# A selective scan relaid as 8 heads x 4 channels x 4 states, with its softplus moved off VectorE

**Profile.** One profiled execution on the slowest core, in us unless ns is written; L12 is line 12 of the kernel. 1 busy time (PEld: TensorE's weight loads), 2 busy tenths in 40 slices (PEclk: granted clock), 3 DMA queues, 4 the chain that ended last, 5 costly groups with the idle time before them and its releaser, 6 DMA issues.

```text
span 492.6 us, 3910 instructions
## 1 busy us (share of the span) xinstructions
PE 357.4 (73%) x930; PEld 92.2 (19%) x930; DVE 412.7 (84%) x562; ACT 299.0 (61%) x404; POOL 201.0 (41%) x163
## 2 busy tenths in 40 slices
PE   1977079939559778597497596595769569568995
PEld 1422023202112112022011021111112112101221
DVE  3999999995271899989998998988998997997644
ACT  1699828988880857577468458658258226326153
POOL 0000000010100588487476575765766545754420
PEclk9989569979859798799699598779696766975878
DMA  8000000000054345555355355255554343530001
GB/s 295 23 0 0 1 0 1 0 1 0 21 127 107 97 107 150 144 143 180 121 133 173 121 135 181 75 142 151 159 135 150 93 108 92 136 81 0 11 0 21
DMA packets 23158, 44.52 MB, mean 90 GB/s; under 512 B 2720, under 2 KB 2720, under 8 KB 22880
## 3 DMA queue, kind: packets, MB, share of 16 engines
q1 hardware_dynamic: 23136, 44.28, 32.0%
HBM read 3.90 MB, written 0.52 MB: 9 GB/s over the span
## 4 chain that ended last, share of the span: by engine, by line
DVE 51%; PE 20%; ACT 14%; issue 13%; DMA 2%; DVEq 0%; SPq 0%; ACTq 0%
DVE turn L866 12%; DVE turn L859 9%; PE bank L541 8%; DVE turn L885 6%; PE bank L649 6%; DVE env L876 5%; ACT bank L1072 3%; PE bank L637 3%; DVE turn L893 3%; ACT env L997 2%; DMA ids_sb<-ids 2%; PE bank L627 2%; ACT L997 1%; DVE tie L838 1%; DVE xd L871 1%
## 5 line engine op out<-in xcount | busy, mean ns | idle before, releaser
L1156 POOL TENSOR_TENSOR env<-turn,hid 128x512 f32<-128x512 f32 x96 | 124.1, 1299 | 87.2 <-DVE turn L866 87.2
L1072 ACT ACTIVATE bank<-xd,neg_A 128x512 f32<-128x512 f32 x128 | 87.4, 688 | 115.6 <-DVE turn L866 115.4
L866 DVE TENSOR_TENSOR_SCAN turn<-bank,turn 128x512 f32<-128x512 f32 x128 | 154.6, 1209 | 0.0
L859 DVE TENSOR_TENSOR turn<-bank,hid 128x512 f32<-128x512 f32 x128 | 85.7, 670 | 20.1 <-PE bank L627 20.1
L627 PE MATMUL bank<-amps,sel_bf 96*128 96x512 bf16 x128 | 56.1, 454 | 62.4 <-DVE turn L859 62.2
L649 PE MATMUL bank<-env,amps 128*64 128x512 f32 x128 | 62.8, 651 | 29.0 <-DVE env L876 15.1
L1156 POOL TENSOR_TENSOR turn<-turn,hid 128x512 f32<-128x512 f32 x32 | 42.7, 1336 | 46.1 <-DVE turn L866 40.7
L637 PE MATMUL bank<-env,const_sb 128*32 128x512 f32 x192 | 57.9, 680 | 0.0
L541 PE MATMUL bank<-env,w_sb 128*128 128x512 f32 (+1 forms) x56 | 40.2, 815 | 12.5 <-ACT env L997 9.2
L955 ACT ACTIVATE env<-xd,neg_half 128x512 f32<-128x512 f32 x64 | 40.4, 711 | 12.6 <-PE bank L649 12.4
L1128 POOL TENSOR_TENSOR xn<-hot,first_split 64x512 f32<-64x512 f32 x4 | 5.1, 1284 | 102.1 <-ACT first_split L989 102.1
(11 more groups left out here) (148 smaller groups left out, 445.9 us busy)
## 6 DMA issues: line engine op xcount, KB each, us to landing
xd<-turn SPq DMA_DIRECT2D x128, 256.0 KB
amps<-turn SPq DMA_DIRECT2D x64, 64.0 KB, 3.1
amps<-first_rest SPq DMA_DIRECT2D x32, 64.0 KB, 3.2
ids_sb<-ids SPq DMA_DIRECT2D x1, 1024.0 KB, 8.0
pos_sb<-pos SPq DMA_DIRECT2D x1, 1024.0 KB, 12.3
w_sb<-w SPq DMA_DIRECT2D x1, 750.0 KB, 10.0
out<-env SPq DMA_DIRECT2D x4, 128.0 KB, 2.3
const_sb<-const SPq DMA_DIRECT2D x1, 491.5 KB, 3.6
```

The lines of the kernel that those rows point to most:

```text
L859: v_.tensor_tensor(drive[c % RC], dx_rep[c % 2][:, :], Bt[:, v % 2, :], ALU.mult).then_inc(s_drive, 1)
L866: v_.tensor_tensor_scan(state[c % RS], decay[c % RD][:, :], drive[c % RC], 0.0, ALU.mult, ALU.add).then_inc(s_state, 1)
L1072: act(decay[c % RD][:, :], dt_rep[c % RP], ACT.Exp, scale=neg_A[:, d, p:p + 1]).then_inc(s_decay, 1)
L1156: tt(hc[c % RH], state[c % RS], Ct[:, v % 2, :], ALU.mult).then_inc(s_hc, 1)
```

**Timings so far.**

| what | before |
| --- | --- |
| time, median of 3 runs | 495.04 us (493.86 to 495.65) |
| profiled execution, its own time / its span | 494.34 us / 492.6 us |
| VectorE (DVE) busy | 412.7 us, 84% of the span |
| TensorE (PE) busy, mean granted clock | 357.4 us, 73%, 0.82 |
| ScalarE (ACT) busy | 299.0 us, 61% |
| GpSimd (POOL) busy | 201.0 us, 41% |
| moved by DMA | 44.52 MB, mean 90 GB/s |

**Computes.**

```python
xi = silu(xi)
proj = xi @ xp_w.T + xp_b
dt = softplus(proj[..., :128] + dt_b)           # 8 heads x 16 channels
Bm = proj[..., 128:256].reshape(Bsz, L, 8, 16)  # 8 heads x 16 states
Cm = proj[..., 256:].reshape(Bsz, L, 8, 16)
A = -exp(A_log).reshape(8, 16, 16)
def step(h, t):
    dA = exp(dtt[..., None] * A)
    h = h * dA + dtt[..., None] * Bt[:, :, None, :] * xt[..., None]
    y = einsum('bhpn,bhn->bhp', h, Ct)
    return (h, y)
y = (ys + xi * D_skip) * silu(z)
return y @ out_w.T + out_b
```

**Patch.** A step now holds 8 heads x 4 channels x 4 states. dt and dt x (two buffers each) are each spread to the 128 rows by 4 DMAs a unit, one for each group of 4 channels a head; C by 4 times 4 DMAs; B by 4 matmuls with a 0/1 matrix; each is used in four steps. The three bf16 parts of dt x, their stacking and VectorE's instructions for them are gone. The softplus correction, dt and dt x move from VectorE to GpSimd, and its `1 + e - 1` to two activations on ScalarE; their slots move to 4, 5 and 6. The sum over states takes four steps at a time. The rows of weights and A are permuted on the host to match.

```diff
-RC = 6
-RP = 7
+M = N_DIM // G
+NL = N_DIM // M
+RC = 4
+RP, RQ, RW = 7, 7, 4
-LEAD_DECAY, LEAD_REP, LEAD_DX = 2, 3, 2
+LEAD_DECAY, LEAD_B, LEAD_DX = 2, 5, 2
-             (4, "C_out"), (3, "dt_log1p"), (3, "dt_out"), (4, "dtx_out"), (5, "dtx_parts"))
+             (4, "C_out"), (4, "dt_log1p"), (5, "dt_out"), (6, "dtx_out"))
 def order(s):
-    half, rest = divmod(s, 2 * PL)
-    l, side = divmod(rest, 2)
-    return 2 * half + side, l
+    return divmod(s, G)
 # sync engine
+            def spread_dt(k):
+                v, g = divmod(k, G)
+                sp_.wait_ge(S["dt"], v + 1)
...
+                if k >= RP:
+                    before, h = divmod(k - RP, G)
+                    sp_.wait_ge(s_decay, P_DIM * before + (M - 1) * G + h + 1)
+                part = dt[32 * g:32 * g + 32, v % 2, :]
+                sp_.dma_start(dt_rep[k % RP], part.unsqueeze(1).to_broadcast([32, NL, SEQ])).then_inc(s_dtrep[k % RP], 16)
+            def spread_dtx(k):
...
+                part = dtx[32 * g:32 * g + 32, v % 2, :]
+                sp_.dma_start(dx_rep[k % RQ], part.unsqueeze(1).to_broadcast([32, NL, SEQ])).then_inc(s_dxrep[k % RQ], 16)
+            def spread_C(k):
+                v, m = divmod(k, M)
+                evacuated(sp_, "C", v)
...
+                part = Ct[32 * m:32 * m + 32, v % 2, :]
+                for l in range(PL):
+                    sp_.dma_start(c_rep[k % RW][32 * l:32 * l + 32, :], part).then_inc(s_crep[k % RW], 16)
+            for v in range(UNITS):
+                k = G * v
+                for g in (0, 1):
+                    spread_dt(k + g)
+                    spread_dtx(k + g)
+                spread_C(k)
+                spread_C(k + 1)
+                for g in (2, 3):
+                    spread_dt(k + g)
+                    spread_dtx(k + g)
+                spread_C(k + 2)
+                spread_C(k + 3)
 # tensor engine
-                mm(dx_rep[c % 2][:, :], sel_bf[:, l, :], stack_hi[0:SPLITS * 32, g, :], start=True, stop=True).then_inc(s_dxrep, 1)
+            def spread_B(k):
+                v, m = divmod(k, M)
+                if m == 0:
+                    evacuated(pe, "B", v)
+                if k >= 2:
+                    pe.wait_ge(s_drive, G * (k - 1))
+                here = slice(32 * m, 32 * m + 32)
+                mm(b_rep[k % 2][:, :], sel[here, :], Bt[here, v % 2, :], start=True, stop=True,
+                   tile_position=(32 * m, 0)).then_inc(s_brep, 1)
-                pe.wait_ge(s_hc, c + 1)
-                mm(y_ps[32 * g:32 * g + 32, :], ssum[:, l, :], hc[c % RH], start=l == 0, stop=l == PL - 1,
+                if g == 0:
+                    pe.wait_ge(s_hc, c + G)
+                mm(y_ps[32 * g:32 * g + 32, :], ssum, hc[c % RH], start=m == 0, stop=m == M - 1,
 # vector engine: the softplus part goes, the drive changes operands
-                    link(v_.tensor_scalar(sp2[:, 0, :], sp[:, 0, :], 1.0, -1.0, ALU.add, ALU.add))
-                    link(v_.tensor_tensor(sp2[:, 0, :], sp2[:, 0, :], sp[:, 0, :], ALU.subtract))
...
-                    link(v_.tensor_tensor(sp2[:, 0, :], sp[:, 2, :], sp2[:, 0, :], ALU.subtract))
-                    v_.tensor_tensor(dt[:, v % 2, :], sp2[:, 0, :], sp[:, 1, :], ALU.add).then_inc(S["dt"], 1)
...
-                    v_.tensor_tensor(dtx[:, 0, :], dt[:, v % 2, :], xi[:, v % 3, :], ALU.mult).then_inc(S["dtx"], 1)
-                v_.tensor_tensor(drive[c % RC], dx_rep[c % 2][:, :], Bt[:, v % 2, :], ALU.mult).then_inc(s_drive, 1)
+                v_.tensor_tensor(drive[c % RC], b_rep[(M * v + m) % 2][:, :], dx_rep[k % RQ], ALU.mult).then_inc(s_drive, 1)
 # scalar engine
                     act(sp[:, 0, :], sp[:, 0, :], ACT.Exp, scale=-1.0).then_inc(S["sp_abs"], 1)
                     ac.wait_ge(S["sp_abs"], v + 1)
+                    act(sp2[:, 0, :], sp[:, 0, :], ACT.Identity, bias=constc("one")).then_inc(S["sp_plus"], 1)
                     act(sp[:, 2, :], sp[:, 0, :], ACT.Ln, bias=constc("one")).then_inc(S["sp_parts"], 1)
+                    ac.wait_ge(S["sp_plus"], v + 1)
+                    act(sp2[:, 0, :], sp2[:, 0, :], ACT.Identity, bias=constc("minus")).then_inc(S["sp_back"], 1)
 # GpSimd
-                    tt(rest[:, 0, :], dtx[:, 0, :], upper, ALU.subtract).then_inc(S["rest"], 1)
...
-                    tt(rest2[:, 0, :], rest[:, 0, :], upper, ALU.subtract).then_inc(S["rest2"], 1)
+                elif name == "dt_log1p":
+                    po.wait_ge(S["sp_back"], v + 1)
+                    tt(sp2[:, 0, :], sp2[:, 0, :], sp[:, 0, :], ALU.subtract).then_inc(S["sp_low"], 1)
+                elif name == "dt_out":
...
+                    tt(sp2[:, 0, :], sp[:, 2, :], sp2[:, 0, :], ALU.subtract).then_inc(S["sp_log"], 1)
+                    po.wait_ge(S["sp_log"], v + 1)
+                    tt(dt[:, v % 2, :], sp2[:, 0, :], sp[:, 1, :], ALU.add).then_inc(S["dt"], 1)
+                elif name == "dtx_out":
...
+                    tt(dtx[:, v % 2, :], dt[:, v % 2, :], xi[:, v % 3, :], ALU.mult).then_inc(S["dtx"], 1)
-                tt(hc[c % RH], state[c % RS], Ct[:, v % 2, :], ALU.mult).then_inc(s_hc, 1)
+                tt(hc[c % RH], state[c % RS], c_rep[k % RW], ALU.mult).then_inc(s_hc, 1)
```

More of the change, by code:

```diff
@@ L63 @@
 RH = 8
-LEAD_DECAY, LEAD_REP, LEAD_DX = 2, 3, 2
+LEAD_DECAY, LEAD_B, LEAD_DX = 2, 5, 2
 LAG = 3
-SUM_LAG, SUM_HOLD = 3, 5
+SUM_LAG = 3
 def columns(parts):
@@ L89 @@
 C128, C128_N = columns(
-    [("sel", PL * 128), ("ssum", PL * 32), ("tri", 128), ("place", TILES), ("eps", 1), ("one", 1), ("mean", D), ("centering", D),
+    [("sel", 128), ("ssum", 32), ("tri", 128), ("place", TILES), ("eps", 1), ("one", 1), ("minus", 1), ("mean", D), ("centering", D),
      ("eye", D), ("vocab", 1), ("batch", BATCH)])
@@ L193 @@
 SLOTS_PE = {5: range(0, 1), 8: range(1, 3), 9: range(3, 7), 11: range(7, EARLY)}
-REPLICATE_AT = 13
+SPREAD_AT = 13
 def early(slots):
@@ L226, in sum_slots @@
     slots = {}
[L227 to L232, removed]
+    for c in range(UNITS * P_DIM):
+        last = c // G * G + G - 1
+        slots.setdefault(min(last + SUM_LAG, UNITS * P_DIM), []).append(c)
     return slots
@@ L252, in side @@
             return slice(D * (b % 2), D * (b % 2) + D)
-        decay, dx_rep, y_ps, shared = bank[0:RD], bank[3:5], bank[5], bank[6:8]
+        decay, b_rep, y_ps, shared = bank[0:RD], bank[3:5], bank[5], bank[6:8]
         ids_sb = sb("ids_sb", [128, BATCH, SEQ], I32)
@@ L362, in evacuated @@
             eng.wait_ge(s_evac[FILL[product, v] % 2], FILL[product, v] // 2 + 1)
-        names = ("rstd1 xn sp_arg sp_abs sp_parts dt dtx rest rest2 gate rstd2 sc2 y1n cgelu h1c rstd3 xn3 hx "
-                 "rankbits out last_out bias sel diag yread outwc").split()
+        names = ("rstd1 xn sp_arg sp_abs sp_parts sp_plus sp_back sp_low sp_log dt dtx gate rstd2 sc2 y1n cgelu h1c rstd3 xn3 hx "
+                 "rankbits out last_out bias diag yread outwc").split()
         S = {n: sem("s_" + n) for n in names}
-        s_stack = [sem(f"s_stack{g}") for g in range(G)]
         s_outdma = [sem("s_outdma0"), sem("s_outdma1")]
         s_dtrep = [sem(f"s_dtrep{i}") for i in range(RP)]
-        s_dxrep = sem("s_dxrep")
+        s_dxrep = [sem(f"s_dxrep{i}") for i in range(RQ)]
+        s_crep = [sem(f"s_crep{i}") for i in range(RW)]
+        s_brep = sem("s_brep")
         s_decay = sem("s_decay")
@@ L392, in build @@
         zs, gated = cut(RT + RE - 1)[:, 0:3], cut(RT + RE - 1)[:, 3:4]
-        dt, dtx, rest = (cut(RT - 2)[:, i:i + n] for i, n in ((0, 2), (2, 1), (3, 1)))
+        dt, dtx = (cut(RT - 2)[:, i:i + 2] for i in (0, 2))
         sp = cut(RT - 1)[:, 0:3]
@@ L398, in build @@
         Bt, Ct = hid1[:, 0:2, 0:SEQ], hid1[:, 2:4, 0:SEQ]
[L401 to L404, removed]
+        amp_rows = amps[:, :, :, :].rearrange("p j s e -> p (j s e)").rearrange("p (i t) -> p i t", t=SEQ)
+        dx_rep = [amp_rows[:, i, :] for i in range(5)] + [first_rest[:, i, 0:SEQ] for i in range(2)]
         hacc = cut(RT + RE - 3, D)
@@ L408, in build @@
         rows = [cut(i)[:, k, :] for i in (*range(RT - 2), *range(RT, RT + RE - 4)) for k in range(SCALES)]
-        rows += [xd[:, i, :] for i in range(RD2)] + [xd2[:, i, :] for i in range(RX)]
-        drive, state, hc = ([rows.pop(0) for _ in range(n)] for n in (RC, RS, RH))
-        dt_rep = rows[-RP:]
+        drive, state, hc, c_rep = ([rows.pop(0) for _ in range(n)] for n in (RC, RS, RH, RW))
+        c_rep[0] = amp_rows[:, 5, :]
+        dt_rep = [xd[:, i, :] for i in range(RD2)] + [xd2[:, i, :] for i in range(RX)]
         wrow = pos_sb[:, 0:1, :]
@@ L438, in _ @@
             sp_.dma_start(pos_sb[:, :, :], pos).then_inc(s_pos_in, 16)
[L440 to L455, removed]
+            def spread_dt(k):
+                v, g = divmod(k, G)
+                sp_.wait_ge(S["dt"], v + 1)
+                if k == 0:
                     sp_.wait_ge(s_env, TILES)
                     sp_.wait_ge(s_turned, TILES)
```

(87 more changed lines are left out.)

34 lines of the change are left out of this document (9 added, 25 removed).

**Effect.** The kernel now needs 0.87% more time.

The changed kernel takes 499.18 us (median of 11 runs, 496.61 to 500.75) beside 495.04 us (median of 11 runs) for the kernel before. The ratio is 1.0087, with a 95% interval of 1.0065 to 1.0109: slower by nearly 1%, where 469 us was forecast. The profiled execution has a span of 495.8 us.

A forecast was written before the change was run, and what follows sets the result against it. The prediction took VectorE to bound the scan stage: 495 us before, less 36 us of work and waits leaving VectorE, plus 10 us coming back, gives 469 us, with a range of 455 to 484 us.

The forecast's parts named there:

- VectorE sets the pace, so what counts is what leaves VectorE's own sequence: Scan stage from about 165 us: VectorE, busy 32.88 of 35 us mid-stretch, bounds the time; 36 us at best leave it.
- The saving itself: Softplus and dtx instructions leaving VectorE: six units cost 20.3 us busy plus 6.9 us waiting; a seventh adds about 4 us.
- What comes back: Scans waiting for decays behind ScalarE's added activations, 1 us a unit, 8 us; at unit 0's start about 1.5 us more.
- Four more instructions a unit fit in GpSimd's time: GpSimd, 23 us busy in 35: about 1.3 us each, some 5 us a unit, fits a 31 us unit with little slack.
- Half of the drive's wait for TensorE is saved, 4 to 5 us: Drive multiply's 9.3 us wait for replicating matmuls: 128 become 32, each serving four steps, so half is saved.
- Transfers should not bind: DMA transfers fall from 39 MB to about 25 MB and should not limit the time.
- The rival that I named, late transfers at the unit starts: dt and dtx reach rows late; VectorE waits about 5 us at seven unit starts, about 500 us; chance of slower 0.07.

**Why the prediction was wrong.**

The forecast was 469 us (455 to 484) for 495 us before; the change made it 499.18 us. The main cause is a part of the change that the forecast gave no term: the sums over states are taken in fours, and each four waits for its fourth read-out. With the sums in pairs in place of fours, and the DMAs of a unit reordered in both kernels, the time is 473.66 us for 498.5: 24.8 us (12.6 us with the DMAs in their first order, 486.57 us for 499.18). With fours TensorE waits 40.1 us for GpSimd's read-outs from 165 to 470 us (none before), everything behind them in its one queue then runs in a burst at 1.2 GHz, and in three units in a row the chain of waits lies on TensorE, and not on VectorE, for 21 us or more.

- **"VectorE sets the pace, so what counts is what leaves VectorE's own sequence" is the step that failed.** It held ScalarE and GpSimd against VectorE in the middle stretch, and not TensorE, which was busy 25.89 of those 35 us. VectorE's busy time did fall by 23.4 us, but its idle time rose by 26.6 us. The saving itself was sized rightly: forecast were 24 us of softplus work and 8 us of waits for its exponential, less 10 us that come back, so 22 us net; in a kernel with pairs and reordered DMAs the move was worth 21.7 us (495.33 us without it, 473.66 us with it). What comes back was put in the wrong place: the scans wait 0.4 us for decays in the changed kernel, where 8 us were taken back for that.
- **"Four more instructions a unit fit in GpSimd's time" failed with it.** They do fit: 1.26 to 1.30 us each, 220.1 us busy of 495.8. But they stand among the read-outs, and the last read-out of the unit's second four comes some 3 us late, just when TensorE has its sums to do. An engine off the path was charged by its capacity, and who waits for it and what stands behind the one who waits was left out. On the old layout, with the sums in pairs, the move alone won nothing (495.86 us): there the drive waited 29.6 us for matmuls behind the sums, for 9.6 us before; with the sums put later it took 486.31 us. But this is not the larger cause in the changed kernel: with the softplus back on VectorE its fours still waited 32.8 us for read-outs, and with pairs the move pays in full although the same read-out still ends 4.4 us after its scan, as in the changed kernel.
- **"Half of the drive's wait for TensorE is saved, 4 to 5 us" did not come.** 128 matmuls became 32, but the drive's wait for TensorE hardly moved (9.6 to 9.0 us from 165 to 470 us) and the gate's wait for the sums rose from 1.4 to 13.5 us. The new layout alone, with the softplus back on VectorE, took 500.7 us.
- **TensorE's clock was not a term of the sum.** Its mean over the execution fell from 0.82 to 0.70. Bf16 matmuls without use, put where TensorE would stand, raised it to 0.819 and saved about 8 us (491.39 us), but they also moved TensorE's waits away from the sums. Where the chain runs more over VectorE a higher clock brought nothing: the fastest kernel, with pairs put later, took 470.99 us at a clock of 0.781, and 473.84 us at 0.816 with filler. Between sums in fours and in pairs, both put late enough that GpSimd is ready, lie 484.05 and 470.99 us; TensorE's clock is the difference seen (0.60 and 0.79 in a middle stretch), but no run changed the clock alone there, so that share is argued, and with it how the 24.8 us divide between waiting and clock.
- **"Transfers should not bind" counted bytes and not the queue.** The bytes fell by 14.9 MB, 14 were forecast. But C's DMAs, at 0.54 us of issue or more each, stood ahead of half of dt and dt x, and behind waits of their own. Putting dt and dt x first was worth nothing clear alone (498.5 us) and 12.9 us once the sums were in pairs (486.57 to 473.66 us).
- **The rival that I named, late transfers at the unit starts, gave the right side and nearly the time (500 us) by luck**: it had 5 us of waits for transfers at each of seven unit starts and the gain lost to waits for decays, but the drive waited 9.4 us for DMAs and the scans 0.4 us for decays, and taking the DMA waits away alone left 498.5 us.

With the fours and the order of the DMAs out of the way and the sums a little later the kernel takes 470.99 us, 0.95 of the kernel before (0.9461 to 0.9539): the saving that was forecast was there, and two queues, TensorE's and SyncE's, hid it.

**What to carry to other kernels.**

Before work is moved to an engine that has time, look at what stands behind its results in the queue of the engine that uses them: an engine with room for 5 us can still be 3 us late, and a queue that waits passes it on to work that has nothing to do with it. Before counting what leaves the busiest engine, look at each of the others, the second busiest above all, and give every part of the change a term, at least a bound. Group small steps only if the group's last input is not the late one, and put issues of DMA in the order in which their data is needed, since the queue's own time, 0.54 us or more each here, and its waits count as well as the bytes. When two obstacles lie one behind the other, taking away the second alone shows nothing (498.5 us here), so try them together (473.66 us) before calling either harmless.

**What the runs showed of the hardware.**

Four sums over states to four strips of 32 columns take as long as two: 1.94 us for eight matmul records in the changed kernel (from 217.96 us), and 1.92 us for four records in the kernel with pairs, both at a granted clock of 0.50 (each fp32 sum leaves two records). TensorE's timeline of the latter:

```profile
208.14 1.92 PE L652 MATMUL bank<-turn,const_sb 128*32 128x512 f32 x4
```

The Trainium skill (TensorE: Matmul & The Clock Gate, Part 3) says that matmuls at different column positions of the array run at the same time; these two rows agree. So at the same clock pairs cost TensorE twice the time of fours for the sums, and the kernel is still faster with them.

In the changed kernel TensorE stayed at a granted clock of 0.50 while it was busy 3.00 of 3.00 us in every window from 218 to 236 us, after it had stood from 215 to 218 us; then the clock rose, to 0.71 from 236 to 239 us and 1.00 from 239 to 242 us. In the kernel before, it held 1.00 from 218 to 236 us while busy 1.35 to 3.00 of 3 us. With pairs (and the DMAs in their first order) TensorE did not stand before the same place: it worked through from 203 us, and the clock rose at 218 us:

```profile
215.00:218.00 3.00, 3.00 (x10) 0.46 (x10) 2.63 (x4) 2.60 (x5) 3.00 (x3) 0.50 0.93 168
218.00:221.00 3.00, 3.00 (x7) 1.00 (x8) 3.00 (x5) 1.11 (x3) 3.00 (x3) 0.98 0.68 155
```

It then held 1.00 up to 233 us. The convolution's six matmuls took 5.38 us at 0.50 in the changed kernel and 2.86 us at the high clock with pairs. Busy time alone does not tell the clock here. What does was not settled.
